# Reordering the Q, K and V projection of a decoder layer: transposes among the products, the norm on ScalarE, V last

### Which function is being tuned?

```python
def reference(x, ctx_1024, W_q, W_k, W_v, W_o, ffn_weights, scale, bias):   # x: 2 x 2048 x 512
    x = x + attention(layernorm(x), W_q, W_k, W_v, W_o)      # 16 heads of 32
    x = x + xattn(layernorm(x), ctx_1024, ctx_1024)
    x = x + ffn(layernorm(x), ffn_weights, scale, bias)
    return x

def attention(x, W_q, W_k, W_v, W_o):
    Q = apply_rope(heads(x @ W_q.T)); K = apply_rope(heads(x @ W_k.T)); V = heads(x @ W_v.T)
    return merge(softmax(Q @ K.T / sqrt(32)) @ V) @ W_o.T
# apply_rope turns each pair (even, odd) of a head: (even*cos - odd*sin, odd*cos + even*sin)
```

### What does the change do?

All products of K and Q now come ahead of V. A block's transposes are split in four parts, which stand among the last four half jobs of the block before. Blocks 1 to 3 are normalised on ScalarE, with a scale and a shift that VectorE works out. In the rotation, VectorE multiplies both halves of a job by the cosine in one instruction, straight from PSUM; GpSimd multiplies both by the sine in one instruction, and does the subtraction and the addition. The bank of a rotated product is free when both the copy and the cosine product have read it. The maxima start at V tile 7 and stand in tiles 7 to 12, 24 of them as before. Loads are reordered: block 2 of x ahead of V's weights, and the last two tables earlier. The orders of ScalarE, VectorE and GpSimd are rewritten to fit.

```diff
-FIRST_MAXIMA = 10
+FIRST_MAXIMA = 7
+EARLY_TAKES = 24
-        ORDER = [("T", 0), ("J", 0), ("J", 1), ("T", 1), ("J", 2), ("J", 3), ("J", 4), ("T", 2), ("J", 5), ("V", 0), ("V", 1),
-                 ("J", 6), ("V", 2), ("V", 3), ("T", 3), ("J", 7), ("J", 8), ("J", 9)] + [("V", i) for i in range(4, KT)]
+        ORDER = [("T", 0, c) for c in range(CH)]
+        for n in range(NBLK):
+            halves = [("J", q, e) for q in range(NJ) if JOBS[q][1] == n for e in range(2)]
+            ahead = [("T", n + 1, c) for c in range(CH)] if n + 1 < NBLK else []
+            at = {len(halves) - CH + c: [chunk] for c, chunk in enumerate(ahead)}
+            for i, half in enumerate(halves):
+                ORDER += at.get(i, []) + [half]
+        ORDER += [("V", i, 0) for i in range(KT)]
...
# loads
                 load_weights(0)
                 load_tables(1)
+                load_x(2)
                 load_weights(2)
-                load_x(2)
                 store(0)
                 store(1)
                 load_x(3)
                 store(2)
+                load_tables(2)
                 store(3)
...
                 stacks.load_queries(sp)
-                load_tables(2)
                 store(4)
+                load_tables(3)
                 store(5)
-                load_tables(3)
...
# VectorE
+                def shifts(n):
+                    p = n % 2
+                    dve.wait_ge(rstd_ok, n + 1)
+                    dve.scalar_tensor_tensor(shift[:, p, :], mv[:, p, :, 0], -1.0, rstd[:, p, :], ALU.mult, ALU.mult).then_inc(shift_ok, 1)
+                def times_cos(q):
...
+                    after(dve, phi, q - 1)
+                    after(dve, plo, q - 1)
+                    dve.wait_ge(evac, g + 2)
+                    cos = tab[:, n % 2, 0:1, :].broadcast_to([P, 2, BLK])
+                    dve.scalar_tensor_tensor(prod[:, p, EC:OC + 1, :], ps[:, bank[g]:bank[g] + 2, :], 1.0 / WS, cos, ALU.mult, ALU.mult).then_inc(cos_ok, 1)
...
+                low(1, 0)
+                statistics(2)
+                low_pair(0)
+                low(1, 1)
+                times_cos(2)
+                low(1, 2)
+                shifts(2)
+                low_pair(1)
+                low(1, 3)
+                times_cos(3)
+                low(2, 0)
+                statistics(3)
+                low_pair(2)
+                low(2, 1)
+                times_cos(4)
...
# TensorE
                 def free_bank(g):
                     if before[g] is not None:
+                        kind, q, _ = products[before[g]]
                         pe.wait_ge(evac, before[g] + 1)
+                        if kind == "J":
+                            pe.wait_ge(cos_ok, q + 1)
...
# ScalarE
+                def normalise(n):
+                    p = n % 2
+                    act.wait_ge(shift_ok, n)
+                    for t in range(TB):
+                        act.activation(xin[:, p, t, :], xin[:, p, t, :], ACT.Identity, bias=shift[:, p, t:t + 1], scale=rstd[:, p, t:t + 1]).then_inc(normed, 1)
...
# GpSimd
+                def rotate(q):
+                    n, p = JOBS[q][1], q % 2
+                    sin = tab[:, n % 2, 1:2, :].broadcast_to([P, 2, BLK])
+                    pool.wait_ge(tab_in[n % 2], 32 * (n // 2 + 1))
+                    pool.wait_ge(evac, number["J", q, 1] + 1)
+                    after(pool, ro_ok, q - 1)
+                    pool.tensor_tensor(prod[:, p, ES:OS + 1, :], raw[:, p, :, :], sin, ALU.mult).then_inc(sin_ok, 1)
+                    pool.wait_ge(sin_ok, q + 1)
+                    pool.wait_ge(cos_ok, q + 1)
+                    pool.tensor_tensor(prod[:, p, EC, :], prod[:, p, EC, :], prod[:, p, OS, :], ALU.subtract).then_inc(re_ok, 1)
+                    pool.tensor_tensor(prod[:, p, OC, :], prod[:, p, OC, :], prod[:, p, ES, :], ALU.add).then_inc(ro_ok, 1)
```

More of the change, by code:

```diff
@@ L146, in take @@
         return out
-    tiles = [[take() if i >= FIRST_MAXIMA else [] for _ in range(CH)] for i in range(KT)]
+    tiles = [[take() if 0 <= CH * (i - FIRST_MAXIMA) + c < EARLY_TAKES else [] for c in range(CH)] for i in range(KT)]
     steps = []
@@ L325, in project @@
         raw = sb("raw", [P, 2, 2, BLK], F32, st)
-        RE, RO, OS, ES = range(4)
+        EC, OC, ES, OS = range(4)
         prod = sb("prod", [P, 2, 4, BLK], F32, st)
@@ L332, in project @@
         rstd = sb("rstd", [P, 2, TB], F32, st)
+        shift = sb("shift", [P, 2, TB], F32, st)
         power = sb("power", [P, TB], F32, st)
@@ L340, in project @@
         tab_in = [sem(f"tab_in{i}", st) for i in range(2)]
-        stats, aggr, var_ok, power_ok, rstd_ok = (sem(n, st) for n in ("stats", "aggr", "var_ok", "power_ok", "rstd_ok"))
+        stats, aggr, var_ok, power_ok, rstd_ok, shift_ok = (sem(n, st) for n in ("stats", "aggr", "var_ok", "power_ok", "rstd_ok", "shift_ok"))
         normed, turned, xhi, xlo = (sem(n, st) for n in ("normed", "turned", "xhi", "xlo"))
-        proj, evac, ec_ok, os_ok, es_ok, oc_ok = (sem(n, st) for n in ("proj", "evac", "ec_ok", "os_ok", "es_ok", "oc_ok"))
+        proj, evac, cos_ok, sin_ok = (sem(n, st) for n in ("proj", "evac", "cos_ok", "sin_ok"))
         re_ok, ro_ok, phi, plo = (sem(n, st) for n in ("re_ok", "ro_ok", "phi", "plo"))
@@ L347, in project @@
         W_ORDER = {1: 0, 0: 1, 2: 2}
-        ORDER = [("T", 0), ("J", 0), ("J", 1), ("T", 1), ("J", 2), ("J", 3), ("J", 4), ("T", 2), ("J", 5), ("V", 0), ("V", 1),
-                 ("J", 6), ("V", 2), ("V", 3), ("T", 3), ("J", 7), ("J", 8), ("J", 9)] + [("V", i) for i in range(4, KT)]
-        products = [(kind, i, e) for kind, i in ORDER if kind != "T" for e in range(2 if kind == "J" else 1)]
+        NJ = len(JOBS)
+        ORDER = [("T", 0, c) for c in range(CH)]
[6 more added lines that the diff above has]
+        ORDER += [("V", i, 0) for i in range(KT)]
+        products = [k for k in ORDER if k[0] != "T"]
         number = {k: g for g, k in enumerate(products)}
@@ L359, in project @@
         before = [max((i for i in range(g) if bank[i] == bank[g]), default=None) for g in range(len(products))]
-        def raw_ok(q, e):
-            return number["J", q, e] + 1
         with nc.Block() as block:
@@ L371, in load_late @@
                 def load_late():
-                    sp.wait_ge(plo, len(JOBS))
+                    sp.wait_ge(plo, NJ)
                     for i, w in enumerate(w_dram[3:]):
@@ L379, in load_tables @@
                     if n >= 2:
-                        sp.wait_ge(oc_ok, 2 * n)
-                        sp.wait_ge(ec_ok, 2 * n)
+                        sp.wait_ge(cos_ok, 2 * n)
+                        sp.wait_ge(sin_ok, 2 * n)
                     for i, t in enumerate((cos_in, sin_in)):
@@ L415, in _ @@
                 stacks.load_queries(sp)
-                load_tables(2)
                 store(4)
+                load_tables(3)
                 store(5)
-                load_tables(3)
-                for q in range(6, len(JOBS)):
+                for q in range(6, NJ):
                     store(q)
-                    if q >= len(JOBS) - 2:
+                    if q >= NJ - 2:
                         a = JOBS[q][2]
-                        sp.wait_ge(stored[a], STORES * len(JOBS) // 2)
+                        sp.wait_ge(stored[a], STORES * NJ // 2)
                         if a == 0:
@@ L436, in low_weights, with statistics @@
                     dve.scalar_tensor_tensor(wT[m][:, 1, c, :], w_raw[m][:, c, :], WS, wT[m][:, 0, c, :], ALU.mult, ALU.subtract).then_inc(w_lo, 1)
-                def norm(n):
+                def statistics(n):
                     p = n % 2
@@ L450, in norm, with normalise_first @@
                     dve.tensor_scalar(var[:, p, :], mv[:, p, :, 1], EPS, None, ALU.add).then_inc(var_ok, 1)
-                def normalise(n):
+                def normalise_first():
+                    dve.wait_ge(rstd_ok, 1)
+                    for t in range(TB):
+                        dve.tensor_scalar(xin[:, 0, t, :], xin[:, 0, t, :], mv[:, 0, t, 0:1], rstd[:, 0, t:t + 1],
+                                          ALU.subtract, ALU.mult).then_inc(normed, 1)
+                def shifts(n):
@@ L453, in normalise @@
                     p = n % 2
                     dve.wait_ge(rstd_ok, n + 1)
[L455 to L464, removed]
@@ L466, in rotate, with low @@
-                def rotate(q):
+                    dve.scalar_tensor_tensor(shift[:, p, :], mv[:, p, :, 0], -1.0, rstd[:, p, :], ALU.mult, ALU.mult).then_inc(shift_ok, 1)
+                def low(n, c):
+                    dve.wait_ge(xhi, CH * n + c + 1)
+                    dve.tensor_tensor(xT[:, 1, n, c, :], ps[:, T_BANKS[c], :], xT[:, 0, n, c, :], ALU.subtract).then_inc(xlo, 1)
+                def times_cos(q):
                     n, p = JOBS[q][1], q % 2
+                    g = number["J", q, 0]
@@ L468, in rotate @@
                     dve.wait_ge(tab_in[n % 2], 32 * (n // 2 + 1))
```

(192 more changed lines are left out.)

### Where does the old version spend its time?

One profiled execution on the slowest core, in us unless ns is written; L12 is line 12 of the kernel. 1 busy time (PEld: TensorE's weight loads), 2 busy tenths in 40 slices (PEclk: granted clock), 3 DMA queues, 4 the chain that ended last, 5 costly groups with the idle time before them and its releaser, 6 DMA issues.

```text
span 454.3 us, 7323 instructions; the slowest of 8 cores (448.3 to 454.3 us)
## 1 busy us (share of the span) xinstructions
PE 403.2 (89%) x2881; PEld 174.0 (38%) x2881; DVE 323.4 (71%) x359; ACT 217.8 (48%) x373; POOL 285.0 (63%) x152
## 2 busy tenths in 40 slices
PE   0879599969959997999999999999999989979874
PEld 0544244524423433334344443444444434333341
DVE  3998896486406986565697887978868972598566
ACT  1517142413210235666567676676744758844131
POOL 1093855187950085698797888979867878855110
PEclk9998778878876887888899999999999999989899
DMA  8942338932499707909129064190730000000001
GB/s 209 281 164 70 75 111 101 165 88 87 87 122 124 198 25 93 216 0 127 15 34 108 2 93 47 31 112 2 96 44 2 1 2 2 1 0 15 33 1 47
DMA packets 18858, 34.44 MB, mean 76 GB/s; under 512 B 2219, under 2 KB 10683, under 8 KB 18184
## 3 DMA queue, kind: packets, MB, share of 16 engines
q1 hardware_dynamic: 18824, 33.98, 41.3%
HBM read 27.64 MB, written 6.29 MB: 75 GB/s over the span
## 4 chain that ended last, share of the span: by engine, by line
PE 38%; DVE 12%; DMA 6%; issue 3%; POOL 2%; SPq 1%; ACT 1%; DVEq 0%
PE ps L1000 10%; PE ps L978 10%; PE ps L280 8%; DMA ks<-k_scr 6%; PE ps L987 4%; DVE rmax L296 3%; PE ps L783 2%; DVE aT L1138 2%; PE ps L819 1%; DVE rc L1133 1%; DVE psum_d L1124 1%; SPq L255 1%; DVE y L900 1%; POOL psum_p L1212 1%; PE ps L1029 1%
## 5 line engine op out<-in xcount | busy, mean ns | idle before, releaser
L296 DVE TENSOR_REDUCE rmax<-ps 128x2 f32<-128x1024 f32 x128 | 155.7, 1223 | 67.3 <-PE ps L280 65.6
L1212 POOL TENSOR_TENSOR psum_p<-psum_p,pr 128x1024 f32<-128x1024 f32 x69 | 163.7, 2372 | 41.4 <-ACT pr L1084 37.5
L1084 ACT ACTIVATE pr<-ps 128x512 f32<-128x512 f32 x256 | 148.6, 597 | 78.0 <-PE ps L978 74.2
L978 PE MATMUL ps<-qs,ks 97*128 97x256 f16 x512 | 100.3, 284 | 2.5 <-POOL ones L1191 2.5
L280 PE MATMUL ps<-ks,qs 96*128 96x512 f16 x256 | 83.4, 410 | 7.5 <-DMA ks<-k_scr 5.7
L1000 PE MATMUL ps<-pr,v_all 128*32 128x256 f32 x1024 | 84.3, 403 | 0.2 <-ACT od L1062 0.2
L978 PEld LDWEIGHTS ps<-qs,ks 97*128 97x128 f16 x512 | 40.0, 99 | 86.7 <-issue 39.7
L547 PE MATMUL ps<-xT,wkT 128*128 128x512 f16 x192 | 51.6, 435 | 5.3 <-DVE xT L464 5.3
L561 PE MATMUL ps<-wvT,xT 128*128 128x512 f16 x192 | 56.2, 444 | 0.0
L547 PEld LDWEIGHTS ps<-xT,wkT 128*128 128x128 f16 x192 | 20.8, 109 | 34.6 <-issue 28.0
L280 PEld LDWEIGHTS ps<-ks,qs 96*128 96x128 f16 x256 | 25.2, 103 | 22.5 <-issue 7.3
(11 more groups left out here) (87 smaller groups left out, 399.6 us busy)
## 6 DMA issues: line engine op xcount, KB each, us to landing
ks<-k_scr SPq DMA_DIRECT2D x48, 256.0 KB, 9.8
k_scr<-pair SPq DMA_DIRECT2D x32, 128.0 KB, 2.1
xin<-in_x SPq DMA_DIRECT2D x3, 1024.0 KB, 11.1
qs<-q_scr SPq DMA_DIRECT2D x12, 128.0 KB, 8.1
xin<-in_x SPq DMA_DIRECT2D x4, 256.0 KB, 4.3
v_all<-in_wk SPq DMA_DIRECT2D x1, 1024.0 KB, 8.8
tab<-in_cos SPq DMA_DIRECT2D x4, 256.0 KB, 10.3
tab<-in_sin SPq DMA_DIRECT2D x4, 256.0 KB, 10.4
```

What stands on the lines that cost most here:

```text
L296: dve.tensor_reduce(self.rmax[:, use.u % 2, use.h:use.h + 2, use.qt, use.kb], self.ring.slot(use), AX_X, ALU.max).then_inc(self.ring.freed, 1)
L978: ins = pe.matmul(ps[:, sc_bank(s, half), i * QH:(i + 1) * QH], ks[u % 3][:, h, k * P:(k + 1) * P], qs[:, f, c * HC + h, :], start=True, s ...
L1084: act.activation(pr[:, s % NP, half, :], ps[:, sc_bank(s, half), :], ACT.Exp, scale=SM_SCALE).then_inc(ex, 1)
L1212: pool.tensor_tensor(acc, first, pr[:, s % NP, :, :].rearrange("p a n -> p (a n)"), ALU.add).then_inc(ps_p, 1)
```

### How fast was the old version?

| | us |
|---|---|
| median of 3 runs | 453.11 |
| the profiled execution's own time | 454.37 |
| its span on the slowest core (core 2) | 454.3 |
| TensorE matmul busy | 403.2 (89%) |
| VectorE busy | 323.4 (71%) |
| GpSimd busy | 285.0 (63%) |
| ScalarE busy | 217.8 (48%) |

### Faster or slower?

The edit saved 4.2% of the run time.

| | before | after |
|---|---|---|
| median on one chip, us | 452.96 (4 runs) | 433.09 (4 runs) |
| the profiled execution's own time | 454.37 | 435.46 |
| its span on the slowest core | 454.3 (core 2) | 433.6 (core 0) |
| span, median of 8 cores | 450.9 | 427.6 |
| mean granted TensorE clock, range of the cores | 0.900 to 0.910 | 0.943 to 0.966 |

The ratio is 0.9575, with a 95% interval of 0.9549 to 0.9601: 19.9 us faster. A kernel's executions are counted further down, unless all are named, where neither die ran over 1% longer than the other at a lower clock and the time stayed within 1.5% of the kernel's shortest.

What follows compares the result with a forecast made beforehand. TensorE was taken to bound the kernel, with little slack in the projection up to about 170 us. Cut waits of 7.1 + 4.5 + 2.3, about 14 us, less about 2 given back, gave 441 us, range 432 to 450.

Steps and rivals of the forecast that it cites:

- 7.1 us of waits for normalised x: TensorE ahead of the transposes: of 18.9 us waiting, 11.8 (first load of x) stay and 7.1 are avoidable.
- the way to the other side: VectorE's in-order queue: late x or table stalls TensorE some 4 us per block, about 456 us; chance of slower 0.08.
- The 4.5 us of waiting for low halves: TensorE's 4.47 us wait at 97.47 for block 3's low halves, expected to be removed.
- The keys' path: Last rotated product to first maxima, 25.2 us; seven V tiles cover 22.3, saving 2.3 us of TensorE's 5.28 us wait.
- VectorE is nearly full: VectorE's work per block in the projection: some 13 us of TensorE's 15, so about 2 us of gain given back.
- The gain should reach the end: Attention after the projection is TensorE's too, so the whole gain should show in the kernel's time.

### Why was the prediction right in its direction and short by eight microseconds?

The prediction was 441 us, in a range of 432 to 450, and the time was 433.09, 19.9 us below the kernel before instead of 12. The direction was right.

**The main cause** of the gain is that TensorE's waits in the projection were cut; at a like clock the spans fell by 11 to 22 us. On the chip of the comparison the new order also kept the clock from staying at 0.81 through the maxima and into attention, which makes up the rest. Both halves are shown:

- Waits, at a high clock. With the projection's weights set to zero, so that no core stays at 0.81, the kernel before took 452.02 us and the changed one 431.85. TensorE's idle time ahead of attention was 43.9 us in the first and 27.0 in the second: waits for low halves fell by 5.7 us, for the first keys by 5.4, for GpSimd at the start of attention by 3.9 and for normalised x by 3.4, and a new one of 2.2 came in.
- Waits, at a low clock. With the transposes of a block put together again, nearly all cores fall to 0.81 as before the change; these cores had a median span of 438 to 439 us, against 449.4 in the kernel before. Here waits for low halves fell by 3.7 us and for the keys by 3.3, and waits for normalised x not at all (6.0 and 6.2).
- Clock. From there to the changed kernel's cores at a high clock (427.8) are another 10 to 11 us. The same rise of the clock in the old order is worth only 2 to 7 us: 447.8 us with zero weights, or 442.9 on the two cores that stayed high, against 449.4.

So the two don't add up from single parts; each is worth more with the other. A faster TensorE in the old order ran into its waits (8.58 us instead of 4.47 for the low halves of block 3, 11.26 instead of 5.28 for the keys).

Point by point:

- *The norm off VectorE and the transposes ahead remove about 7.1 us of waits for normalised x.* The step is right in kind only at a high clock, and its term was mis-sized. By the rows of the two compared profiles, 5.65 of the 7.1 us were left (5.02 and three small ones). They stand ahead of block 3. Its x was asked for at 41.99 us, when block 1 had been transposed, and came late (VectorE waited 3.22 us for it), and after the statistics VectorE had two low pairs, two low halves and a cosine product to do ahead of the shift. That is the in-order hold-up that was named as the way to the other side, in one block out of three. Still the new order needs the hand-over to ScalarE: with the normalisation put back on VectorE and all else as changed, the kernel took 451.42 us, and cores at a high clock 437.0 instead of 427.9.
- *The 4.5 us of waiting for low halves go, because the norm has a whole block's time.* Right in size (4.47 us became 0, and 8.58 at a high clock), but the rows name another cause. In the kernel before, VectorE was idle for 6.29 us until the third sine table had come, at 89.71 us, and did a rotation before the low halves; at a full clock TensorE came to them sooner and they came no earlier (97.92 against 97.47 us). The change also loads this table earlier, and no engine waits for one any more. Read from the rows, the load is what held them; no run moved the loads alone, so how much of the gain they bring is not shown.
- *The keys' path stays at 25.2 us, and about 3 of 5.3 us of waiting remain.* The path held (89.2 to 115.0 us, 25.8). The seven V tiles and three more products covered less of it, since they ran at 20.92/87 = 0.240 us each instead of 0.265: 4.57 us remained.
- *VectorE is nearly full, which gives back 2 us.* Its loads were about right (the cosine product took 1.22 us against some 1.4, the low pair 1.56 against 1.86), but what it gave back was the one wait of 5 us ahead of block 3.
- *The step that failed most*: every term was priced at the clock of the old rows, as if the clock were given. The rows of the kernel before had 0.81 in them from 65 to 200 us in every stretch without a wait, and the change acts on it. Busy time fell by some 21 us ahead of and in attention, for the same instructions, and waits that a slow TensorE had hidden came out: the third set of keys, 0.42 us before, held it 3.54 us.
- *The gain should reach the end.* It did: attention started 22.1 us sooner (median of the cores), and the spans fell by 23.3.

That the cores left at a low clock gained 11 us, close to the 12 of the forecast, is in part luck: the 7.1 us for normalised x did not come there, and in the profiles idle time over the whole span fell by 8 to 10 us and busy time by 4.

Why the transposes' place moves the clock is not settled. Shown is that moving nothing but them moves it on most cores, that with products of zeros it made 1.2 us in single runs, and that it is not sure: on a third chip 16 of 40 cores of the changed kernel had a mean clock below 0.94, against 32 of 32 with the transposes together, and the ratio to the kernel before was 0.9635 there (0.9601 to 0.9669) instead of 0.9575 (0.9549 to 0.9601). How much of the waits' part is due to the earlier tables, to the larger parts of the rotation and to the new order was not taken apart; the 9 us of the hand-over are what the new order would lose without it, not a share of the gain over the kernel before.

### What carries over to other kernels?

Before you book a slower clock as the cause of a gain, ask what a full clock would be worth in the old order: one run with zero operands told here that it was worth little, because the waits behind it took it back. The wait of an engine that runs at 0.81 is a lower bound; price it at full clock as well. And follow a wait one step further than the engine that it names: TensorE waited for VectorE, which was busy only 71% of the span, and VectorE had stood idle for a load of a table, with the work that TensorE wanted behind it in its order.

### What did the runs show of the hardware?

- The granted clock of 0.81 comes and goes by pairs of cores: 0 and 1, 2 and 3, 4 and 5, 6 and 7 had it together, while other pairs of the same die stood at 1.00. The Trainium skill (TensorE: Matmul & The Clock Gate, section "Seeing it yourself") tells of a peak-current limiter that takes a whole die to 13/16 of the clock under dense products on three or more of its cores, and that operands of zeros don't trip it. The level agrees (13/16 is 0.81), and so do the zeros: no 0.81 in three such profiles. That it takes the whole die doesn't agree: in one execution of the changed kernel cores 4 to 7 had 0.970 to 0.974 and the other four 0.911 to 0.919, and in others a single pair fell.
- A fall to 0.81 either passed soon or stayed long. In the profile of the changed kernel on the first chip every core fell two to four times and came back within 5 to 26 us. Where it stayed, apart from stretches at 0.50 behind waits, it mostly lasted some 160 us, whatever stage came meanwhile: from 40 to 202 and from 64 to 226 us in the kernel before, from 70 to 232 with the transposes together, from 70 to 230 and from 121 to 283 in one execution of the changed kernel on the third chip. What decides between the two is not shown.
- The same maxima stage of the same kernel, with the same instructions, ran at 0.81 on two pairs of cores and at 1.00 on the other two in that last execution.
- A normalisation of 128x512 on VectorE took 0.53 to 0.55 us where GpSimd was idle, and mostly 1.48 to 1.50 us beside GpSimd's operations of 512 elements, so the mean of 950 ns in the kernel before is of two prices. Put back on VectorE in the new order, where GpSimd's parts are larger, it took up to 2.67 us (1537 ns on average); on ScalarE it took 803 ns. The shift of 128x4 that VectorE works out took 0.16 us with GpSimd idle and up to 2.32 beside it.
